# Norm scale and shift on the turned tiles, a shift moved to GpSimd, and an earlier input load, in an eight-sample mixed-layer kernel

**Profile.** One profiled execution on the slowest core, in us unless ns is written; L12 is line 12 of the kernel. 1 busy time (PEld: TensorE's weight loads), 2 busy tenths in 40 slices (PEclk: granted clock), 3 DMA queues, 4 the chain that ended last, 5 costly groups with the idle time before them and its releaser, 6 DMA issues. The chain is left out here.

```text
span 5477.8 us, 69802 instructions
## 1 busy us (share of the span) xinstructions
PE 4692.1 (86%) x22038; PEld 2198.6 (40%) x22038; DVE 3509.5 (64%) x8259; ACT 2756.3 (50%) x5134; POOL 1480.0 (27%) x1876
## 2 busy tenths in 40 slices
PE   4679897998889887898878988799887998989888
PEld 2134344443444324443344433454334443444344
DVE  5766856668556784667755687556865568466445
ACT  2256553555536554375542655446654465436453
POOL 2712720136100461106401074011730127200200
PEclk8899998999989999899989999899988999999799
DMA  3411320123101231013210132001320113201000
GB/s 131 148 35 59 117 63 1 47 67 114 48 3 55 75 110 34 3 55 98 87 34 16 41 120 83 17 30 47 123 68 9 36 58 114 66 2 55 1 28 7
DMA packets 150490, 315.67 MB, mean 58 GB/s; under 512 B 16209, under 2 KB 24913, under 8 KB 150113
## 3 DMA queue, kind: packets, MB, share of 16 engines
q1 hardware_dynamic: 150128, 311.17, 17.9%
HBM read 307.89 MB, written 3.21 MB: 57 GB/s over the span
## 5 line engine op out<-in xcount | busy, mean ns | idle before, releaser
L196 PE MATMUL BANKS<-WB 128*128 128x512 bf16 x1616 | 448.0, 428 | 188.2 <-DVE XN L446 56.5
L770 POOL TENSOR_TENSOR heads_work<-heads_work,heads_c_all 128x512 f32<-128x512 f32 x384 | 487.1, 1271 | 325.3 <-DVE heads_work L804 312.6
L1516 ACT ACTIVATE heads_prob<-BANKS 128x512 f32<-128x512 f32 (+3 forms) x768 | 376.8, 518 | 284.6 <-PE BANKS L1411 278.2
L212 POOL TENSOR_TENSOR rstd<-rstd,WF 128x4 f32<-128x4 f32 x24 | 24.2, 1007 | 1658.2 <-DVE rstd L230 1658.2
L737 PE MATMUL BANKS<-heads_work,WF 128*128 128x512 f32 x768 | 441.0, 660 | 0.4
L196 PEld LDWEIGHTS BANKS<-WB 128*128 128x128 bf16 x1616 | 165.3, 107 | 432.1 <-issue 199.5
L406 POOL TENSOR_TENSOR rstd<-rstd,WF 128x4 f32<-128x4 f32 x48 | 48.5, 1010 | 938.5 <-DVE rstd L427 937.7
L1411 PE MATMUL BANKS<-heads_parts_kT,heads_parts_qT 64*128 64x512 bf16 (+3 forms) x768 | 237.8, 359 | 67.9 <-DVE heads_nmax L1557 47.3
L1554 DVE CUSTOM_DVE_ANT_0 BANKS<-BANKS,WF 128x384 f32<-128x384 f32 (+3 forms) x512 | 243.4, 502 | 68.9 <-PE BANKS L1411 65.6
L2156 ACT COPY attn_probt<-BANKS 128x512 f32<-128x512 f32 x384 | 223.9, 583 | 126.1 <-PE BANKS L2082 123.7
L2177 DVE CUSTOM_DVE_ANT_0 attn_biased<-BANKS,attn_toep 128x512 f32<-128x512 f32 x384 | 263.1, 685 | 34.1 <-DMA attn_toep<-bias_line 25.4
(11 more groups left out here) (892 smaller groups left out, 10541.3 us busy)
## 6 DMA issues: line engine op xcount, KB each, us to landing
heads_c_all<-bc_rows SPq DMA_DIRECT2D x384, 256.0 KB, 3.2
heads_b_all<-bc_rows SPq DMA_DIRECT2D x192, 256.0 KB, 3.6
attn_toep<-bias_line SPq DMA_DIRECT2D x96, 448.0 KB, 4.3
last_x_w<-in_w SPq DMA_DIRECT2D x48, 512.0 KB, 3.8
s_c_all<-bc_rows SPq DMA_DIRECT2D x64, 256.0 KB, 3.3
yheads_c_all<-bc_rows SPq DMA_DIRECT2D x64, 256.0 KB, 3.1
s_b_all<-bc_rows SPq DMA_DIRECT2D x32, 256.0 KB, 3.7
yheads_b_all<-bc_rows SPq DMA_DIRECT2D x32, 256.0 KB, 3.5
```

The costliest lines, as they stand in the source:

```text
L196: nc.tensor.matmul(bank, ident_b, bc(ident_b[:, 0:1], [P, SEQ]), start=True, stop=True)
L770: nc.gpsimd.tensor_tensor(work[:, m % RW, :], work[:, m % RW, :], c_all[:, m % RC, :], ALU.mult).then_inc(rd, 1)
L1516: nc.scalar.activation(prob[:, i % PR, lo:hi], bank("T", i)[:, lo:hi], ACT.Exp).then_inc(exped, 1)
```

**Starting point.**

- time, median of 3: 5484.77 us (5479.66 to 5489.24)
- profiled execution's own time: 5479.63 us, span 5477.8 us
- busy, share of the span: PE 86%, DVE 64%, ACT 50%, POOL 27%
- granted TensorE clock, mean: 0.929 of full speed
- at the opening of the first `last` stage (752 to 762 us): granted clock 0.50, DMA share 0.60, 185 GB/s
- four scalings of 128x128 in ln1, DVE, together: 1.11 us
- the same four in the last sample's ln2: 1.12 us
- one centring of 128x128 on DVE in the attention's norm, median: 0.280 us
- first loads of the stage: `last_x_w` x3 from 751.17 us, `XIN` from 753.57 us: issued in this order

**Task.**

```python
def _layernorm(x, axis=-1, eps=1e-05):
    m = jnp.mean(x, axis=axis, keepdims=True)
    v = jnp.var(x, axis=axis, keepdims=True)
    return (x - m) / jnp.sqrt(v + eps)
...
    def _forward(x, Wq, bq, ..., g1, be1, g2, be2):       # inside _L2_ffn_ref
        ...                                                # attention with 16 heads of 8
        attn_out = ao @ Wo + bo
        x1 = _layernorm(x + attn_out, g1, be1)             # ln1
        gate_logits = x1 @ Wg + bg                         # 8 experts, top 2
        ...
        h = jax.nn.gelu(jnp.einsum('bsd,edf->bsef', x1, W1) + b1, approximate=False)
        y = jnp.einsum('bsef,efd->bsed', h, W2) + b2
        moe_out = jnp.einsum('bse,bsed->bsd', comb, y)
        return _layernorm(x1 + moe_out, g2, be2)           # ln2
...
    x = x + _L2_attn_ref(_layernorm(x), ...)
    x = x + _L2_ffn_ref(_layernorm(x), ...)
    x = x + _L3_attn_ref(_layernorm(x), ...)               # ln3 is this norm
    x = x + _L3_ffn_ref(_layernorm(x), ...)
```

**Modification.** It does four things in the `last` stage. In ln1 the gain and shift are applied while the turned tile is taken out of PSUM (per partition, by ScalarE for one half and VectorE for the other), and the untransposed copy `Y` gets them afterwards. In ln2 VectorE subtracts the mean ahead of the wait for the reciprocal root, and then multiplies by root and gain in one instruction; the shift is left out there and added by GpSimd to `X` during the attention before. The copy of `XM` into `X` stands after ln3 and not before it. The load of `XIN` is issued first in the stage.

```diff
--- before.py
+++ after.py
@@ -392,7 +392,8 @@
             due[i] = next(streams[i], None)
 
     def norm_parts(st, tag, src, dst, small, at, dst_t=None, banks=None, rms=False, sq=None, gain_t=None, gain=None,
-                   shift=None, after=None, spare=None, idle=0, later=(), scaled_by_act=False):
+                   shift=None, after=None, spare=None, idle=0, later=(), scaled_by_act=False,
+                   columns=None, gained=None):
 
         s_stats, s_mv, s_rstd = small
         ch, normed, turned = st.sem(f"{tag}_chain"), st.sem(f"{tag}_normed"), st.sem(f"{tag}_turned")
@@ -425,29 +426,33 @@
                     last = V.bn_aggr(s_mv[:, j, :], s_stats[:, j, :])
                 link(last)
                 V.tensor_scalar(s_rstd[:, :], s_mv[:, :, 1], EPS, None, ALU.add).then_inc(shifted, 1)
-            if scaled_by_act:
+            if scaled_by_act or gained is not None:
                 for j in range(NJ):
                     last = V.tensor_scalar(dst[:, j, :], src[:, j, :], s_mv[:, j, 0:1], None, ALU.subtract)
+            if scaled_by_act:
                 last.then_inc(centred, 1)
             else:
+                if gained is not None:
+                    link(last)
                 yield at + 3.2
                 dve.wait_ge(rooted, 1)
             for j in range(0 if scaled_by_act else NJ):
-                if rms:
+                if gained is not None:
+                    ins = V.scalar_tensor_tensor(dst[:, j, :], dst[:, j, :], s_rstd[:, j:j + 1], gained, ALU.mult, ALU.mult)
+                elif rms:
                     ins = V.tensor_scalar(dst[:, j, :], src[:, j, :], s_rstd[:, j:j + 1], None, ALU.mult)
                 else:
                     ins = V.tensor_scalar(dst[:, j, :], src[:, j, :], s_mv[:, j, 0:1], s_rstd[:, j:j + 1],
                                           ALU.subtract, ALU.mult)
-                if gain is None:
-                    ins.then_inc(normed, 1)
-            if gain is not None:
-                link(ins)
-                link(V.tensor_tensor(dst[:, :, :], dst[:, :, :], bc(gain.unsqueeze(1), [P, NJ, D]), ALU.mult))
-                V.tensor_tensor(dst[:, :, :], dst[:, :, :], bc(shift.unsqueeze(1), [P, NJ, D]), ALU.add).then_inc(normed, NJ)
+                ins.then_inc(normed, 1)
             if dst_t is not None:
                 yield at + 4.6
                 dve.wait_ge(turned, NJ)
-                if gain_t is not None:
+                if columns is not None:
+                    V.tensor_scalar(dst_t[:, HALF:], banks[1][:, HALF:], columns[0], columns[1], ALU.mult, ALU.add).then_inc(ready, 1)
+                    link(V.tensor_tensor(dst[:, :, :], dst[:, :, :], bc(gain.unsqueeze(1), [P, NJ, D]), ALU.mult))
+                    link(V.tensor_tensor(dst[:, :, :], dst[:, :, :], bc(shift.unsqueeze(1), [P, NJ, D]), ALU.add))
+                elif gain_t is not None:
                     V.tensor_scalar(dst_t[:, HALF:], banks[1][:, HALF:], gain_t, None, ALU.mult).then_inc(ready, 1)
                 else:
                     V.tensor_copy(dst_t[:, HALF:], banks[1][:, HALF:]).then_inc(ready, 1)
@@ -478,7 +483,10 @@
                     nc.scalar.activation(dst[:, j, :], dst[:, j, :], ACT.Copy, scale=s_rstd[:, j:j + 1]).then_inc(normed, 1)
             yield at + 4.4
             act.wait_ge(turned, NJ // 2)
-            if gain_t is not None:
+            if columns is not None:
+                nc.scalar.activation(dst_t[:, 0:HALF], banks[0][:, 0:HALF], ACT.Identity, scale=columns[0],
+                                     bias=columns[1]).then_inc(ready, 1)
+            elif gain_t is not None:
                 nc.scalar.activation(dst_t[:, 0:HALF], banks[0][:, 0:HALF], ACT.Copy, scale=gain_t).then_inc(ready, 1)
             else:
                 nc.scalar.copy(dst_t[:, 0:HALF], banks[0][:, 0:HALF]).then_inc(ready, 1)
@@ -509,7 +517,7 @@
         relued, crows, rows_put, dud = (st.sem(n) for n in ("relued", "bc_rows", "bc_put", "du_done"))
 
         def sync(sp):
-            yield -3.0
+            yield -100.0
             sp.dma_start(XIN[:, :, :], fetch()).then_inc(xin_ld, 16)
             for d in range(2):
                 yield 33.0 + 8.0 * d
@@ -1177,7 +1185,7 @@
         Y = st.sb("Y", [P, NJ, D])
         freed = st.sem("x_taken")
         ln1 = norm_parts(st, "ln1", XN, Y, SMALL, 0.0, dst_t=XT, banks=(PS[5], PS[4]), gain=W("g1"), shift=W("be1_2"),
-                         spare=PS[7], idle=10)
+                         spare=PS[7], idle=10, columns=(W("g1_T"), W("be1_2_T")))
         comb2, comb2_t = st.sb("comb2", [P, NJ, E2]), st.sb("comb2_t", [E2, SEQ])
         comb3, comb3_t = comb2, comb2_t
         shared = ExitStack()
@@ -1186,7 +1194,7 @@
             gate2 = gates(box, XT, W("Wg2"), E2, comb2, comb2_t, bias=W("bg2"), eps=0.0, tag="g2", home=PS[6])
             moe2 = experts_parts(box, "x2", gate2, ln1.ready, None, None, W("b1_2"), None, None, W("b2_2", E2), E2,
                                  FF // P, comb2, comb2_t, Y, 7.4, 2.0, stream=w2)
-        ln2 = norm_parts(st, "ln2", Y, XN, SMALL, 73.0, gain=W("g2"), shift=W("be2_2"))
+        ln2 = norm_parts(st, "ln2", Y, XN, SMALL, 73.0, gained=W("g2"))
         ln3 = norm_parts(st, "ln3", XO, XN, SMALL, 79.0, dst_t=XT, banks=(PS[5], PS[4]), after=(freed, 1), spare=PS[4], idle=8, later=((ln2.normed, NJ), (freed, 1)))
         shared = ExitStack()
         with shared:
@@ -1218,10 +1226,11 @@
             yield from ln2.vector(dve)
             dve.wait_ge(ln2.normed, NJ)
             nc.vector.tensor_tensor(XO[:, :, :], X[:, :, :], XN[:, :, :], ALU.add).then_inc(freed, 1)
+            yield from ln3.vector(dve)
             if copy_next:
                 dve.wait_ge(freed, 1)
                 nc.vector.tensor_copy(X[:, :, :], XM[:, :, :])
-            for layer in (ln3, memo, ln4, moe3):
+            for layer in (memo, ln4, moe3):
                 yield from layer.vector(dve)
 
         pieces = Pieces()
@@ -1596,6 +1605,8 @@
             if bias is not None:
                 yield at - 24.0
                 nc.gpsimd.tensor_tensor(add_to[:, :, :], add_to[:, :, :], bc(bias.unsqueeze(1), [P, NJ, D]), ALU.add).then_inc(biased, 1)
+                yield at - 18.0
+                nc.gpsimd.tensor_tensor(X[:, :, :], X[:, :, :], bc(W("be2_2").unsqueeze(1), [P, NJ, D]), ALU.add)
 
         def vector(dve):
             yield at + 2.8
@@ -2380,6 +2391,7 @@
         ("qkv3", with_swapped(np.concatenate([g[n_ + "Wq"], g[n_ + "Wk"], g[n_ + "Wv"]], 1), np.arange(2 * D))),
         ("Wg2", g[n_ + "Wg"]), ("bg2", rows(g[n_ + "bg"])),
         ("b1_2", feat(g[n_ + "b1"].ravel())), ("b2_2", g[n_ + "b2"]),
+        ("g1_T", g[n_ + "g1"][:, None]), ("be1_2_T", g[n_ + "be1"][:, None]),
         ("g1", rows(g[n_ + "g1"])), ("be1_2", rows(g[n_ + "be1"])), ("g2", rows(g[n_ + "g2"])), ("be2_2", rows(g[n_ + "be2"])),
         ("qkv4", g[t + "W_qkv"].T), ("o4", g[t + "W_o"].T), ("Wg3", g[k + "Wg"].T),
         ("b1_3", feat(g[k + "b1"].ravel())), ("b3_3", feat(g[k + "b3"].ravel())), ("b2_3", g[k + "b2"]),
```

**Estimate beforehand.** The prediction took the kernel, where the change acts, to be bound by a VectorE chain between two matmul streams, eight times over. It summed 11 + 16 - 3 = 24 us saved, giving 5461 us, range 5445 to 5475.

**Outcome.** Change in run time: -0.45%.

The changed kernel takes 5459.09 us (median of 8 runs, 5450.60 to 5467.99) against 5482.22 us before (8 runs, 5471.41 to 5497.54): a ratio of 0.9955, 95% interval 0.9939 to 0.9970. The forecast was 5461 us.

The account below looks back on a forecast made before the run.

Parts of the forecast that it names:

- The opening: Start of the `last` stage up to the gate: 1.6 us less in six samples, 0.9 in two without XIN, 11 us.
- the idle products: Ten idle products in the opening hold TensorE until 755.64 us; the transposes then wait for them alone, starting near 755.65.
- ln2 and ln3: The later norms of the stage: finished earlier, six samples at 2.1 us in the mean and two at 1.6, 16 us.
- a collision that might be escaped: ln2's multiplication beside GpSimd's 2.34 us product: saving about 1.5 us if it still collides, about 3 if it escapes.
- The moved copy: Copy of XM into X: brings nothing more, as idle products after the norm hold the transposes.
- GpSimd's extra addition: Shift added by GpSimd in the attention: 1.09 us each, up to 9 us if the scan waits, counted as 3.
- sixteen idle products: After the norm's end, 5.42 us of idle products hold the transposes, so only the norm's earlier end counts.
- The way to a slower time: Weights late behind XIN and GpSimd's work holding the scan: 3 us lost per sample, 5509 us; chance of slower 0.03.

**Why the time was right and the sum behind it only in part.**

**The main cause.** The whole gain of the change is matched by its smallest piece, the load of the next input ahead of the weights. With that line alone the kernel took 5460.33 us (ratio 0.9964), with the whole change 5459.09 us (0.9955). VectorE had stood still until XIN landed behind three weight loads, with the gate's work behind it in the same list, and ScalarE's first activation for the experts behind the gate's exponential; its waits for XIN fell from 19.7 us in eight loads to 8.6 us in the two at the program's start. From the first norm to the end of the first experts the load alone took 18.6 us out of the eight samples (735.5 to 716.9): 8.7 us up to the gate, and 9.9 us behind it. In the fifth sample, the one followed in detail, half of the 2.5 us gained came from the earlier first expert product and half from a half-clock stretch late in the experts that ended sooner (the same eight matmuls took 1.05 us there instead of 1.91). Why that stretch ended sooner stays open. The other parts nearly cancel: with the load first, ln2's part brought 11 us (5460.33 to 5449.17 us), and ln1's part then cost 10 us (5449.17 to 5459.09 us).

**The opening: 11 us forecast, from the shorter norm and the early load together.** The forecast took 1.6 us for each of six samples and 0.9 for each of two, by the start of the gate. Up to the gate's first instruction the size was about right: 76.1 us fell to 63.5 over the eight samples, and the idle products do bound the transposes, 4.22 us after the norm's first instruction. The step that failed is that what the gate gains passes on to the end. The experts behind it took 4.8 us more (659.4 to 664.2), so 7.8 us were left. Nor did the shorter norm bring its share where an input is loaded: those six openings took 51.0 us in sum with the whole change and 51.0 with the load alone, and only the two samples without a load got shorter by the norm, by 4.0 us. With the load early and TensorE at full clock the gate even started later with the new norm (8.52 us after the norm's first instruction instead of 7.74, in the second sample), because VectorE now does its 1.4 us of gain and shift for Y between the turned tile and the gate, and no longer beside the idle products. The shorter norm does not move the statistics of XIN while the load is late: alone it left the six openings at 9.45 to 10.47 us and the time at 5480.82 us against 5482.76. With the load early, the changed kernel runs the gate's products and the first up products at full clock, and then TensorE waits: 2.77 us idle for ScalarE, followed by the first expert product at 1.87 us for eight matmuls instead of 1.05. The half-clock stretch had moved from products that cost next to nothing onto the experts, in all six samples with a load. With ln1 as before and all the rest changed, opening and experts took 97.2 us instead of 99.0 in the mean of the six samples with a load, and the kernel 5449.17 us. That ln1's change makes these stretches longer is shown by that run and by its reverse, the load and ln1 without ln2's part (98.9 us, 5478.87 us). That the 2.77 us of idle time is what lowers the clock is read from the traces and was not tried by itself. Nor is it the whole cost: of the 2.4 us that the fifth sample lost against the load alone, 1.3 us had come up by the pause of 6.96 us late in the experts, and 1.1 us by the half-clock stretch behind that pause, which lasted longer.

The Trainium skill, page TensorE: Matmul & The Clock Gate, section HAM oscillation — how this bites in real kernels, describes TensorE being slowed again by waits between bursts, so that the next burst starts cold. The pause of 6.96 us late in the first experts agrees with it: the eight matmuls behind it took 2.08 us. The 1.87 us behind the shorter idle time of 2.77 us would fit the same description, but no run here changed that idle time alone.

**ln2 and ln3: 16 us forecast, almost 4 of them on a collision that might be escaped.** The forecast took 2.1 us for each of six samples, a mean between 1.5 with the collision and 3 without, and 1.6 for each of the other two. The multiplication by root and gain collided in all six: four of them took 3.14 us beside GpSimd's product of 2.34 us. The ln2 stretch fell by 1.43 us in every sample, from 8.01 to 6.58 in the six and from 6.01 to 4.58 in the two that have no such product, 11.5 us in sum. That is the mis-sized term: 1.43 instead of 2.1. With GpSimd's product put ahead of the root in its list, the four took 1.14 us and the stretch 4.58 us in every sample, and the profiled span fell from 5457.6 to 5445.4 us. ln3 and the memory layer took another 3.1 us less, which brings the measured sum to 14.6; but with ln1 put back alone they took only 0.3 us less than before (457.2 against 457.5), so these 3.1 us are not shown to be ln2's.

The Trainium skill, page SBUF — State Buffer, section Who interferes with whom, says that a VectorE instruction with two SBUF inputs contends with a GpSimd instruction that reads SBUF. The 3.14 us beside the product and the 1.14 us away from it agree.

**The moved copy and GpSimd's extra addition.** The forecast gave the copy nothing, since sixteen idle products hold the transposes; they did hold them, and took 6.14 us after the change instead of 5.42, which gives back 0.7 us of the earlier norm in that sample. The copy was not tried apart. GpSimd's addition was put at 1.09 us per sample and takes 1.27; the forecast counted 3 us in sum for it. Nothing is shown waiting for it, and what the attentions took varies by more than 3 us from one profiled kernel to the next, so this term stays open.

**The way to a slower time** was weights that come late behind XIN. They did not: no wait of TensorE for the experts' weights is shown, and XIN landed 3.2 us after its issue instead of 5.8.

So the time, 5461 us forecast and 5459.09 measured, rests on terms that erred in both directions: an early load worth twice what the whole opening was given, and a norm change that took half of that back. That they add up to the measured time is in part luck.

**What to carry to other kernels.**

Look first for a small load that is queued behind large ones while an in-order engine waits for it: one moved line was worth as much as a rewrite of two norms. A shorter chain ahead of TensorE is worth what reaches the next stretch bound by TensorE; read the durations of the first matmuls there, before and after, since a gain can be spent by the half-clock stretch landing on them. Where a short VectorE instruction has a maximum several times its median, look at what GpSimd runs at that moment and move that, rather than rewriting the instruction.

**What the runs showed of the hardware.**

- The same eight matmuls took 1.05 us or 1.87 to 2.08 us, by the place where the half-clock stretch fell. With one line moved in the list of loads, experts whose code had not changed took 9.9 us less; in the sample followed in detail part of it is a half-clock stretch that ended sooner.
- Parts of a change did not add: ln1's part moved the time by -2 us alone, by +18 us on top of the early load, and by +10 us on top of the early load with ln2's part; ln2's part by -4 us alone and -20 us on top of the other two. The differences of 18, 10 and 20 us stand out from the scatter of the runs; those of 2 and 4 us do not.
- GpSimd's product held one of four VectorE instructions for 2 us whether that was a scaling with one tensor operand (3.12 us for the four before) or a multiplication with two (3.14 us after).
